# One decoder layer with routed experts: the engines' step orders rewritten, and identity products added to TensorE's early iterations

**Trace summary.** The page is one execution under the profiler, slowest core; times in us unless marked ns, Lnnn a source line. Parts: engine busy times, 40 slices in busy tenths (PEclk is TensorE's granted clock), DMA queues, the critical chain, the costliest instruction groups (busy, mean ns, idle before and its releaser), DMA issues.

```text
span 961.9 us, 16964 instructions
## 1 busy us (share of the span) xinstructions
PE 675.7 (70%) x6010; PEld 468.5 (49%) x6010; DVE 608.8 (63%) x1589; ACT 488.9 (51%) x851; POOL 344.6 (36%) x498
## 2 busy tenths in 40 slices
PE   2667768586877787878787878787876765488700
PEld 2434444444444564656464646464644453478700
DVE  4466576574748686868686868676868352754455
ACT  1343545353436565656565656565656352266545
POOL 4112040313213161616161616161615142534554
PEclk9677787675758797979797979797979685799955
DMA  4633011010111322222222232222223131678544
GB/s 130 245 150 116 17 53 56 14 57 14 56 63 56 113 71 103 76 104 78 104 77 104 80 101 77 104 80 101 74 101 111 69 106 67 222 267 282 175 134 137
DMA packets 63938, 99.66 MB, mean 104 GB/s; under 512 B 6280, under 2 KB 54544, under 8 KB 57840
## 3 DMA queue, kind: packets, MB, share of 16 engines
q1 hardware_dynamic: 59312, 89.01, 27.0%
q0 software_dynamic: 4544, 9.58, 2.9%
HBM read 58.79 MB, written 38.99 MB: 102 GB/s over the span
## 4 chain that ended last, share of the span: by engine, by line
PE 38%; DVE 23%; DMA 11%; issue 10%; POOL 7%; ACT 7%; SPq 3%; POOLq 0%; ACTq 0%; DVEq 0%
PE U L1550 6%; PE R L1327 5%; DMA xqT_s<-x_nmT 3%; DVE x L997 3%; PE Y L1341 3%; PE U L1448 3%; DVE key_hit L1130 3%; PE X L1436 3%; PE R L1296 3%; DVE x_nmx L1048 3%; DVE nmx L947 2%; DMA y_dram<-y_rows,xg 2%; DMA probs<-y_dram 2%; ACT probs L769 2%; DMA h_full<-in_L_ffn_w_dram 2%
## 5 line engine op out<-in xcount | busy, mean ns | idle before, releaser
L947 DVE TENSOR_REDUCE nmx<-R 128x4 f32<-128x1024 f32 x128 | 156.3, 1221 | 120.9 <-PE R L1296 120.8
L769 ACT ACTIVATE probs<-R 128x1024 f32<-128x1024 f32 x128 | 131.4, 1027 | 75.6 <-PE R L1327 73.8
L647 POOL TENSOR_TENSOR cross_rs<-cross_ve,minus_half 128x2 f32<-128x2 f32 x16 | 11.6, 723 | 333.0 <-DVE cross_ve L991 333.0
L711 POOL DMA_INDIRECT y_dram<-y_rows,xg x78 | 77.2, 989 | 59.6 <-DVE y_rows L1146 41.6
L1327 PE MATMUL R<-qT_s,kT_s 64*128 64x256 bf16 x512 | 92.6, 310 | 5.1 <-ACT probs L769 4.2
L1296 PE MATMUL R<-kT_s,qT_s 64*128 64x256 bf16 x512 | 73.4, 323 | 14.3 <-DVE nmx L947 14.3
L1327 PEld LDWEIGHTS R<-qT_s,kT_s 64*128 64x128 bf16 x512 | 46.3, 106 | 50.1 <-ACT probs L769 21.1
L1341 PE MATMUL Y<-probs,v_sb 128*32 128x256 f32 x1024 | 68.5, 399 | 0.0
L1525 PE MATMUL R<-xh,wb 128*128 128x256 f32 x248 | 60.8, 313 | 11.0 <-DVE xl L1138 10.3
L1550 PE MATMUL U<-wb,h_hi 128*128 128x256 f32 x248 | 58.1, 373 | 11.0 <-DVE y_rows L1146 10.3
L693 POOL TENSOR_TENSOR h_lo<-h_full,h_hi 128x512 fp32r<-128x512 f32 x46 | 57.2, 1263 | 2.0 <-ACT h_hi L843 1.9
(11 more groups left out here) (242 smaller groups left out, 1687.5 us busy)
## 6 DMA issues: line engine op xcount, KB each, us to landing
wb<-w_table SPq DMA_DIRECT2D x39, 1024.0 KB, 4.9
rows_dram<-blank SPq DMA_DIRECT2D x17, 1088.0 KB, 5.1
w_table<-wb SPq DMA_DIRECT2D x8, 1024.0 KB, 6.1
xg<-rows_dram SPq DMA_DIRECT2D x39, 136.0 KB, 4.7
h_full<-in_L_ffn_w_dram SPq DMA_DIRECT2D x16, 256.0 KB, 4.4
probs<-y_dram SPq DMA_DIRECT2D x32, 128.0 KB, 2.3
x_sb<-in_x_dram SPq DMA_DIRECT2D x16, 128.0 KB, 3.0
out_dram<-x_probs SPq DMA_DIRECT2D x16, 128.0 KB, 1.9
```

What stands on the lines that cost most here:

```text
L711: pool.indirect_dma_start(out=y_dram[:, :], out_offset=bass.IndirectOffsetOnAxis(ap=xg[:, j % XSLOT, c, D:D + 1].bitcast(U32), axis=0), in ...
L769: nc.scalar.activation(probs[:, q % 2, 1024 * (n % 2):1024 * (n % 2) + 1024], R[:, 2:4, :].rearrange("p a n -> p (a n)"), ACT.Exp, scale=S ...
L947: nc.vector.tensor_reduce(nmx[:, c, :, 2 * hg:2 * hg + 2], R[:, 0:2, :].rearrange("p a (g s) -> p a g s", g=2), AX.X, ALU.max, negate=True ...
```

**Old kernel.**

- time, median of 3 runs: 967.39 us (965.6 to 968.45)
- the profiled execution: its time, its span: 964.14 us, 961.9 us
- mean granted TensorE clock: 0.789
- TensorE busy: 675.7 us (70%)
- TensorE weight load busy: 468.5 us (49%)
- VectorE busy: 608.8 us (63%)
- ScalarE busy: 488.9 us (51%)
- GpSimd busy: 344.6 us (36%)
- chain that ended last: PE 38%, DVE 23%, DMA 11%, issue 10%

**Reference program.**

```python
x = layernorm(x + attn(x))          # binarized weights: mean|W| * sign(W), softmax over 256 keys
x = layernorm(x + xattn(x, ctx))    # cross attention on 64 context rows per batch
x = layernorm(x + ffn(x))           # 8 experts, 2 per token

# ffn
probs = softmax(xf @ router_w.T)
top_w, top_idx = top_k(probs, 2)
top_w = softmax(top_w)
combine = sum(one_hot(top_idx, 8) * top_w[..., None], axis=1)
h = silu(einsum('td,efd->tef', xf, w1))           # 512 hidden
y = einsum('tef,edf->ted', h, w2) * expert_scale
out = einsum('te,ted->td', combine, y)
```

**Patch.** Every engine's list of steps per iteration gets a new order, also in the tail and in the last stage; and in iterations 0 to 6 TensorE gets four further steps, two `warm_up` and two `warm_down`, each with six products of identity matrices into banks that are free at that time, whose results nothing reads. The lists of some engines also turn by a part of an iteration, so that a step that stood at the end for batch b stands at the start of the next iteration.

```diff
@@ -84,6 +84,7 @@
 
 
 TAIL = list(tiles_of(B - 1))
+FIRST_TILED = next(i for i in range(STEPS) if tiles_in(i))
 
 
 def decoder_layer(nc, x, ctx_in, Wq, bq, Wk, bk, Wv, bv, Wp, bp, xw_q, xb_q, xw_k, xb_k, xw_v, xb_v,
@@ -329,27 +330,27 @@
 
         def order_sp(step):
             step("load")(0)
-            for i in range(-2, STEPS + 2):
+            for i in range(-2, STEPS + 1):
                 coming, next_, pre, new, mid, old, last, gone = aged(step, i)
                 tile_m1 = tiled(step, i + 1)
                 prepare_m1 = prepared_in(step, i + 1)
                 prepare = prepared_in(step, i)
-                prepare(1), blanking(step, i - 2), new("load_ctx"), load_later(step, i + 1), prepare(2), prepare(3)
-                new("split_max"), tile_m1(0, "fetch"), tile_m1(0, "fetch_rows"), mid("split_max_x"), prepare_m1(0)
-                tile_m1(1, "fetch"), tile_m1(1, "fetch_rows"), prepare(4), prepare(5)
-            for j in range(TAIL[0] - 4, NT):
-                tail(step, j + 4)("fetch"), tail(step, j + 4)("fetch_rows")
+                prepare(3), blanking(step, i - 1), new("split_max"), prepare(4), prepare(5), tile_m1(0, "fetch")
+                tile_m1(0, "fetch_rows"), mid("split_max_x"), prepare_m1(0), tile_m1(1, "fetch")
+                load_later(step, i + 1), pre("load_ctx"), prepare_m1(2), tile_m1(1, "fetch_rows"), prepare_m1(1)
+            for j in range(TAIL[0] - 5, NT):
+                tail(step, j + 5)("fetch"), tail(step, j + 5)("fetch_rows")
             for b in range(0, B + 5):
-                last_of(step, b - 5)("scale_ffn"), last_of(step, b)("gather")
+                last_of(step, b)("gather"), last_of(step, b - 5)("scale_ffn")
 
         def order_pool(step):
-            for i in range(-1, STEPS + 2):
+            for i in range(-2, STEPS + 2):
                 coming, next_, pre, new, mid, old, last, gone = aged(step, i)
                 tile = tiled(step, i)
                 tile_1 = tiled(step, i - 1)
-                old("norm_cross"), tile_1(0, "send"), tile_1(1, "send"), blanking(step, i - 2), pre("split_q")
-                old("route_weights"), pre("split_k"), mid("norm_self"), tile(0, "silu", 0), tile(0, "silu", 1)
-                old("place"), pre("bias_x"), tile(1, "silu", 1), tile(1, "silu", 0)
+                tile_1(1, "send"), mid("norm_self"), blanking(step, i - 1), old("route_weights"), tile(0, "silu", 0)
+                tile(0, "silu", 1), old("place"), tile(1, "silu", 1), pre("bias_x"), tile(1, "silu", 0)
+                tile(0, "send"), mid("norm_cross"), next_("split_k"), next_("split_q")
             for j in range(TAIL[0], NT):
                 tail(step, j)("send")
             for b in range(-3, B):
@@ -361,18 +362,19 @@
                 tile = tiled(step, i)
                 tile_1 = tiled(step, i - 1)
                 prepare = prepared_in(step, i)
-                old("stack_xq"), new("stack_k"), mid("exp", 0), old("split_max_x"), prepare(0), prepare(1)
-                mid("exp", 1), prepare(2), tile_1(1, "finish"), old("exp_x", 0), prepare(3), mid("exp", 2)
-                old("exp_x", 1), old("collect_x"), mid("exp", 3), mid("transpose_ctx"), pre("project_x"), prepare(4)
-                mid("exp", 4), mid("exp", 5), mid("exp", 6), old("transpose_x2"), mid("exp", 7), tile(0, "turn")
-                pre("split_q"), old("route"), mid("collect"), prepare(5), pre("split_k"), tile(1, "turn")
-                mid("stack_context"), old("route_top"), mid("transpose_y"), tile(0, "silu", 0), tile(0, "silu", 1)
-                new("split_max"), mid("transpose_x1"), tile(1, "silu", 0), tile(1, "silu", 1), tile(0, "finish")
-            for j in range(TAIL[0] - 1, NT + 2):
-                tail(step, j)("silu", 0), tail(step, j - 2)("finish"), tail(step, j + 1)("turn")
-                tail(step, j)("silu", 1)
-            for b in range(0, B + 3):
-                last_of(step, b)("mix"), last_of(step, b - 3)("scale_ffn")
+                new("stack_k"), tile_1(0, "finish"), old("stack_xq"), mid("exp", 0), mid("exp", 1)
+                old("split_max_x"), prepare(0), mid("exp", 2), old("exp_x", 0), tile_1(1, "finish"), prepare(1)
+                prepare(2), old("exp_x", 1), prepare(3), mid("exp", 3), old("collect_x"), mid("transpose_ctx")
+                mid("exp", 4), pre("project_x"), mid("exp", 5), prepare(4), mid("exp", 6), old("transpose_x2")
+                mid("exp", 7), prepare(5), pre("split_k"), old("route"), pre("split_q"), tile(0, "turn")
+                mid("collect"), mid("stack_context"), tile(1, "turn"), mid("transpose_y"), old("route_top")
+                tile(0, "silu", 0), new("split_max"), tile(0, "silu", 1), tile(1, "silu", 0), mid("transpose_x1")
+                tile(1, "silu", 1)
+            for j in range(TAIL[0] - 1, NT + 1):
+                tail(step, j)("silu", 0), tail(step, j + 1)("turn"), tail(step, j)("silu", 1)
+                tail(step, j - 1)("finish")
+            for b in range(2, B + 6):
+                last_of(step, b - 6)("scale_ffn"), last_of(step, b - 2)("mix")
 
         def order_dve(step):
             for i in range(-1, STEPS + 2):
@@ -380,39 +382,42 @@
                 tile = tiled(step, i)
                 tile_1 = tiled(step, i - 1)
                 prepare = prepared_in(step, i)
-                new("maximum", 0), prepare(0), prepare(1), new("maximum", 1), prepare(2), prepare(3)
-                tile_1(1, "finish"), new("maximum", 2), new("maximum", 3), old("normalize_x"), old("norm_cross")
-                new("maximum", 4), mid("context"), pre("project_qk"), new("maximum", 5), old("scale_cross")
-                new("maximum", 6), pre("project_v"), mid("split_context"), old("route"), tile(0, "turn")
-                new("maximum", 7), old("route_top"), mid("normalize"), new("split_max"), old("route_weights")
-                mid("project_out"), mid("norm_self"), prepare(4), tile(1, "turn"), prepare(5), mid("scale_self")
-                old("place"), mid("project_q"), mid("split_xq"), pre("stack_q"), old("pick"), tile(0, "finish")
-                mid("maximum_x", 0), mid("maximum_x", 1), mid("split_max_x")
-            for j in range(TAIL[0] - 3, NT):
-                tail(step, j + 1)("silu", 1), tail(step, j)("finish"), tail(step, j + 3)("turn")
-                j == TAIL[0] - 3 and step("weigh")(), tail(step, j + 2)("silu", 0)
-            for b in range(-1, B + 2):
-                last_of(step, b - 1)("norm_ffn"), last_of(step, b + 1)("mix"), last_of(step, b - 2)("shift_ffn")
+                prepare(0), prepare(1), old("maximum_x", 0), old("maximum_x", 1), old("split_max_x")
+                new("maximum", 0), prepare(2), prepare(3), new("maximum", 1), new("maximum", 2), tile_1(1, "finish")
+                new("maximum", 3), old("normalize_x"), old("norm_cross"), new("maximum", 4), old("scale_cross")
+                pre("project_qk"), mid("context"), prepare(5), new("maximum", 5), pre("project_v")
+                mid("split_context"), old("route"), new("maximum", 6), prepare(4), old("route_top"), tile(0, "turn")
+                new("maximum", 7), mid("normalize"), new("split_max"), old("route_weights"), mid("project_out")
+                mid("norm_self"), tile(1, "turn"), mid("scale_self"), old("place"), mid("project_q")
+                mid("split_xq"), tile(0, "finish"), old("pick"), pre("stack_q")
+            for j in range(TAIL[0], NT + 3):
+                tail(step, j - 2)("silu", 0), tail(step, j - 1)("turn"), tail(step, j - 2)("silu", 1)
+                tail(step, j - 3)("finish"), j == TAIL[0] + 1 and step("weigh")()
+            for b in range(-4, B):
+                last_of(step, b + 2)("norm_ffn"), last_of(step, b + 1)("shift_ffn"), last_of(step, b + 4)("mix")
 
         def order_pe(step):
             for i in range(-2, STEPS + 2):
                 coming, next_, pre, new, mid, old, last, gone = aged(step, i)
                 tile = tiled(step, i)
+                tile_1 = tiled(step, i - 1)
                 prepare = prepared_in(step, i)
-                old("split_max_x"), prepare(0), prepare(1), new("maximum", 0), mid("exp", 1), new("maximum", 1)
-                prepare(2), prepare(3), prepare(4), prepare(5), old("exp_x", 0), mid("exp", 2), new("maximum", 2)
-                old("exp_x", 1), old("values_x", 0), mid("exp", 3), old("values_x", 1), new("maximum", 3)
-                mid("transpose_ctx"), old("normalize_x"), pre("project_x"), mid("values", 0), mid("context")
-                new("maximum", 4), mid("exp", 4), pre("project_qk"), mid("exp", 5), new("maximum", 5)
-                mid("values", 1), mid("exp", 6), new("maximum", 6), pre("project_v"), old("transpose_x2")
-                mid("exp", 7), old("route"), new("maximum", 7), tile(0, "turn"), mid("values", 2), mid("values", 3)
-                mid("stack_context"), tile(1, "turn"), mid("normalize"), tile(0, "up", 0), mid("transpose_y")
```

(47 more changed lines are left out.)

**Outcome.** Run time went down by 5.3%.

The changed kernel takes 916.83 us (median of 4 runs, 915.87 to 918.6), beside 967.92 us before: a ratio of 0.9472, with a 95% interval of 0.9439 to 0.9506, or 51 us less. The profiled execution took 915.87 us, with a span of 914.0 us.

The account below looks back on a forecast made before the run. The prediction took a chain that changes engine often, with TensorE partly at half clock, to bound the iteration. Savings of 24 us (FFN iterations), 6 (identity products) and 3 (end) sum to 33 us, giving 934 us, range 905 to 970.

Parts of the forecast that it names:

- the predicted 33: Whole kernel: the sum of the predicted savings in us, 24 from FFN iterations, 6 from identity products, 3 at the end.
- No engine is full, and a chain that changes engine sets the iteration: Iterations with two FFN tiles, 47 to 48 us: TensorE busy 38.5 of every 48, VectorE 34.7, so a cross-engine chain binds.
- 2.2 us per iteration with FFN work, from waits and clock: Iterations with FFN tiles: net saving from shorter TensorE waits and higher clock together, 11 iterations, 24 us.
- picking still stands ahead of the maxima: VectorE's order: picking of tiles still precedes the cross scores' maximum, so only some of TensorE's 3.2 us wait goes.
- the 3.2 us wait for the maxima: FFN iterations: TensorE waits 3.2 us each for VectorE's maximum of the cross scores, which stands behind the picking of tiles.
- Half of the transfer's wait gone, filled by the second tile's down products: FFN iterations: TensorE's 1.3 us wait for the transfer of the cross maxima was to lose half, filled by down products.
- Identity products net 1.5 us in four early iterations: Iterations 0 to 6: 24 products each cost about 3.2 us of TensorE but raise its clock; net 6 us over four.
- The last stage gains 3 us, the tail nothing: At the end, gathers no longer wait behind a store nor the shift behind the mix: 3 us; FFN tail tiles unchanged.
- The way to the other side: picking now delays stacked q by over 2 us: Every iteration: shifted scores held back, new lulls; 1 us lost in 17 iterations gives 985 us; chance of slower 0.21.
- TensorE's 2.1 us wait for the scaled self norm: FFN iterations: one of three TensorE waits counted by the prediction, 2.1 us of 6.6 us in all.

**Why the time fell, and where the prediction was right or wrong.**

The kernel went from 967.92 to 916.83 us, 51 us less; 934 us was predicted, with a range of 905 to 970. The direction, and the iterations with FFN work as the main place, were right. A third of the gain (17 of 51 us) was missed, and 6 us of the predicted 33 were put down to identity products that bring nothing. The cause of the largest part was not seen, so that the time lies in the range is in part luck.

The main cause is VectorE's step of picking tiles. Before, one comparison of 8 numbers in it took 2.43 to 2.82 us in eight iterations with FFN work, while GpSimd ran two subtractions of 1.26 us beside it; each time it ended 0.03 us behind them. In the new order it meets GpSimd's DMA issues instead and takes 0.23 us. With the picking alone moved behind the placing of rows in the kernel before, the time fell from 971.97 to 947.27 us (ratio 0.9759, interval 0.9676 to 0.9843). With the picking alone put behind the evacuation of stacked q in the changed kernel, where it meets the subtractions again, the time rose from 916.83 to 945.29 us (28 us, or 23 us by the ratios, 0.9472 and 0.9707, each to its own kernel before), and an iteration with FFN work took 48.1 us in place of 44.3, which is all that the change had gained there. The Trainium skill, "SBUF — State Buffer", section "SBUF: two separate sides", says that GpSimd and VectorE share one pair of SBUF ports when the VectorE instruction is in a two-port mode or has two inputs in SBUF; the one that starts first holds the pair for its whole length, and the other is fully blocked. The trace agrees as to the blocking: all eight long comparisons before end 0.03 us behind a subtraction, sixteen stretched instructions in the kernel with the picking put back end 0.03 to 0.07 us behind one, and VectorE's maximum over scores in PSUM, which starts with such a subtraction in the changed kernel, keeps its 1.20 us. It goes further than one instruction's length: a comparison whose row starts at 601.21 us was held over a subtraction whose row starts at 601.44 us and over the next one too. Which ports an instruction holds stands in no trace; shown is that its length follows GpSimd's.

The second cause is a filled wait on TensorE. With only the first 16 value products of self attention moved ahead of the first shifted cross scores in the kernel before, the time fell from 969.27 to 947.44 us. They take 1.07 us in a wait for a transfer; the granted clock in the 8 us behind it was 1.00 in place of 0.79, and 16 cross score products took 1.24 us in place of 1.83. Both moves together gave 931.93 us, 37 us less, and in the profile they took the stretch from batch 0 to batch 15 from 691.2 to 647.8 us, where the whole change has 647.1.

The third is the loops behind the iterations. The last stage took 44.6 us before and 35.2 us after, and 35.5 us with only these loops changed; the ratio of that kernel, 0.9888, has an interval of 0.9805 to 0.997. But the same loops make the stretch before it longer. Over eight profiled kernels, tail and last stage together took 180.7 to 184.5 us in the four with the old loops and 174.6 to 178.7 us in the four with the new ones, some 6 us less.

Point by point:

- **No engine is full, and a chain that changes engine sets the iteration.** Right. VectorE was busy for 63% of the span before and after, TensorE for 70% and 75%, and moving one step of one engine moved the time by 2%.
- **2.2 us per iteration with FFN work, from waits and clock.** Right in kind, too small: 3.4 us (47.7 to 44.3). The step that failed is "picking still stands ahead of the maxima": the prediction took the 3.2 us wait for the maxima as the price of an order that the change keeps. For the most part it was the price of what GpSimd did meanwhile: in the changed kernel the longest such wait is 0.3 us, and 4.6 us with the picking put back beside the subtractions. The profile before had the answer, 2.75 us for one comparison of 8 numbers where others take 0.22, and the prediction named the picking without asking why it was so long.
- **Half of the transfer's wait gone, filled by the second tile's down products.** Right that it is filled, and undersized. The new order puts both the down products and 16 value products there; the value products were tried alone, the down products were not. The value products took the wait from 1.34 to 0.53 us and an iteration from 44.0 to 42.0 us without FFN work and from 47.7 to 45.7 us with it: more than the length of the wait that was priced.
- **Identity products net 1.5 us in four early iterations.** Wrong cause. The distance of two early batches did fall, by 2.7 us (44.0 to 41.3), but it is 41.3 us without these products too, and the whole kernel without them took 918.46 us, not to be told from 916.83. The order did it; moving the value products alone gave 2.0 of the 2.7 us.
- **The last stage gains 3 us, the tail nothing.** The mechanism, gathers no longer behind a store and the shift no longer behind the mix, fits, but the size was 9.4 us. Which of the two, or of ScalarE's changed lag, brings it was not tried apart. The tail, put at nothing, lost 2.0 us, and over the eight profiles some 4 us. The start, which had no term, lost 3.6 us (88.0 to 91.6); with the value products alone moved it took 91.3 us, so the loss seems to come with that move.
- **The way to the other side: picking now delays stacked q by over 2 us.** It did not happen: the picking takes 1.3 us when it isn't stretched. What this order would cost if the picking still met the subtractions was not tried.

What stays open: the two moves (37.3 us, measured together) and the loops behind the iterations (some 6 us, from the profiles) make some 44 us of the 51 by the medians, and all but about 1 us of the 47.9 in the profiles' spans (40.1 and 6.7 us), if they add; no run tried the three together. The other moved steps were not tried one by one, among them those that took away TensorE's 2.1 us wait for the scaled self norm, which is still there with the two moves alone; some of them may help and others hurt. That the higher clock, and not the 1.07 us of work taken out of a later place, brings most of the second cause is read from durations and not isolated.

**What to carry to other kernels.**

Before an order is changed, look for small instructions that take many times their least duration, and for what the neighbouring engine runs at that time: a 0.2 us VectorE step beside GpSimd elementwise work cost 2.5 us an iteration, and moving the picking in VectorE's list, without removing anything, was worth 25 us by the medians. Fill a wait of TensorE with work that has to be done anyway rather than with products that nothing reads: 16 useful products an iteration, moved to the right place, gave 22 us; 168 that nothing reads gave nothing measurable. An order found for one engine must be read against its neighbours', since a swap of two steps that shortens one path (q ready earlier) cost 23 to 28 us here through another.

**What the runs showed of the hardware that was not expected.**

- A VectorE instruction that meets GpSimd elementwise instructions in a row can be held over more than one of them. The comparison at 601.21 us, whose own work is 0.22 us, starts during an addition that ends at 601.49 us and is held until 603.96 us, over both subtractions behind it (2.48 us), and the other seven long ones end behind the second subtraction too. It isn't so each time: in the kernel with the picking put back, a comparison was done at 599.29 us, behind the first of three elementwise instructions.
- It strikes instructions of one partition and 8 elements as hard as full ones: 2.75 us for `key_hit` in place of 0.22. The two scalings of 128 by 128 elements after self attention took 1.30 us each before, 0.33 at the least; the new order relieved one of the two.
- GpSimd's DMA issues beside the same comparison stretched it to no more than 0.37 us.
- The granted clock rose without an effect on the time where TensorE waits for others: 0.84 with and 0.78 without the identity products, at the same 41.3 us between two batches.
